# First cross-attention of a two-layer block rewritten: pipeline order, affine, value bias, key layout and context product

### What is the reference?

```python
def _ln(t, w, b):
    m = jnp.mean(t, axis=-1, keepdims=True)
    v = jnp.var(t, axis=-1, keepdims=True)
    return (t - m) * jax.lax.rsqrt(v + 1e-6) * w + b
def _attn(q, k, v):                      # 16 heads of 16
    p = softmax(einsum('bhqd,bhkd->bhqk', q, k) * 16 ** -0.5)
    return einsum('bhqk,bhkd->bhqd', p, v)

# _L0_xattn_ref(x, y): 64 context rows, the last 16 with weights of their own
q     = _ln((x @ Wq + bq).reshape(b, s1, H, HD), qn_w, qn_b)
k     = _ln(y_main @ Wk + bk, kn_w, kn_b);      v     = y_main @ Wv + bv       # interleaved per head
k_dca = _ln(..., kn_dca_w, kn_dca_b);           v_dca = ...                    # y_dca @ Wkv_dca + bkv_dca
ctx   = _attn(q, k, v) + _attn(q, k_dca, v_dca)
return ctx @ Wo + bo

x = x + _L0_xattn_ref(_layernorm(x), ctx_1024, ...)      # the part that is rewritten
x = x + _L0_ffn_ref(_layernorm(x), ...)
x = x + _L1_xattn_ref(_layernorm(x), ctx_1024, ...)
x = x + _L1_ffn_ref(_layernorm(x), ...)
```

### Which lines change?

- The steps are reordered. In step i: transposes and query/key projection of tile i+2, head norm, turned heads, values and scores of tile i+1, the whole softmax of tile i, probabilities turned, context and output of tile i-1. Buffers of the norm become two deep; the scores of a tile end its step on the tensor engine.
- Head norm: GpSimd's three Newton steps become one on VectorE (in a first guess of six operations) and two on GpSimd, and GpSimd, not VectorE, does the multiplication by the root. The affine part goes into ScalarE's copies of the turned heads (a scale and a bias for each partition, from `cols`).
- Turned heads are no longer padded to 32: four transposes for each tile in place of eight. Keys are written block-diagonal for pairs of heads, so that a score matmul covers two heads: 16 of 128 columns in place of 32 of 64.
- The value bias is folded into the output bias (`bo_bc`), the values are projected straight to the two halves of the block, and ScalarE copies them in place of VectorE's additions. The context comes out turned, which leaves out one copy and two transposes.
- ScalarE, not VectorE, normalises x. The maxima and their subtraction run over both score banks at once: two instructions each in place of four. One exponential in place of two.
- Removed lines stand in the listing above and are not repeated below. Loads at the start are reordered, with 13 small loads of parameter rows.

```diff
...
+        def first_guess(dve, base, half, total, y, tmp):
+            dve.tensor_scalar(half, total, 0.5 / HD0, 0.5 * QK_EPS, ALU.mult, ALU.add).then_inc(ln_steps, 1)
+            dve.wait_ge(ln_steps, base + 1)
+            dve.tensor_scalar(y.bitcast(U32), half.bitcast(U32), 1, None, ALU.logical_shift_right).then_inc(ln_steps, 1)
+            dve.wait_ge(ln_steps, base + 2)
+            dve.tensor_scalar(y.bitcast(U32), y.bitcast(U32), -1.0, RSQRT_MAGIC_HALF, ALU.mult, ALU.add).then_inc(ln_steps, 1)
+            dve.wait_ge(ln_steps, base + 3)
+            dve.tensor_tensor(tmp, y, y, ALU.mult).then_inc(ln_steps, 1)
+            dve.wait_ge(ln_steps, base + 4)
+            dve.scalar_tensor_tensor(tmp, tmp, -1.0, half, ALU.mult, ALU.mult).then_inc(ln_steps, 1)
+            dve.wait_ge(ln_steps, base + 5)
+            dve.scalar_tensor_tensor(y, tmp, 1.5, y, ALU.add, ALU.mult).then_inc(ln_steps, 1)
...
             def step(i, k):
...
                 t = i + 1
                 if live(t, NT):
+                    pool.wait_ge(ln_steps, LN_N * (t + 1))
+                    newton_steps(pool, NEWT_N * t, qk_rstd[:, t % 2, :], qk_half[:, t % 2, :], qk_tmp[:, t % 2, :])
+                    pool.wait_ge(newton, NEWT_N * (t + 1))
+                    after(pool, t_done, t)
+                    pool.tensor_tensor(qk_norm[:, :, :], qk_cent[:, t % 2, :, :],
+                                       qk_rstd[:, t % 2, :].unsqueeze(2).to_broadcast([P, 2 * H, HD0]), ALU.mult).then_inc(scaled, 1)
+                for c in chunks(i):
+                    pool.wait_ge(magic_steps, 2 * c + 2)
+                    part = slice(c * W_CHUNK, (c + 1) * W_CHUNK)
+                    pool.tensor_tensor(w0_raw[:, part], w0_raw[:, part], rnd[:, c % 2, :], ALU.add).then_inc(w0_steps, 1)
+                    if c != chunks(i)[-1]:
+                        rounded(c)
+                t = i
+                if live(t, NT):
+                    pool.wait_ge(inv_ready, t + 1)
+                    for seg, (lo, hi) in enumerate(((0, MAIN), (MAIN, S))):
+                        pool.tensor_tensor(prob[:, t % 2, :, lo:hi], prob[:, t % 2, :, lo:hi],
+                                           sinv[:, t % 2, seg, :].unsqueeze(2).to_broadcast([P, H, hi - lo]), ALU.mult).then_inc(prob_ready, 1)
+                for c in chunks(i)[-1:]:
+                    rounded(c)
+                if live(t, NT):
+                    if t == 0:
+                        pool.wait_ge(bo_ready, 1)
                     pool.wait_ge(xhat_ready, t + 1)
                     pool.tensor_tensor(x_sb[:, t, :], x_sb[:, t, :], bo_bc[:, :], ALU.add).then_inc(x_biased, 1)
...
             def step(i, k):
...
+                t = i + 1
+                if live(t, NT):
+                    dve.wait_ge(sq_ready, t + 1)
+                    after(dve, scaled, t - 1)
+                    dve.tensor_reduce(qk_mean[:, :], qk_sq[:, :, :], AX.X, ALU.add).then_inc(ln_steps, 1)
+                    dve.wait_ge(ln_steps, LN_N * t + 1)
+                    first_guess(dve, LN_N * t + 1, qk_half[:, t % 2, :], qk_mean[:, :], qk_rstd[:, t % 2, :], qk_tmp[:, t % 2, :])
+                t = i
+                both = banks[:, 5 * 512:7 * 512].rearrange("p (h s) -> p h s", s=S)
+                if live(t, NT):
+                    dve.wait_ge(s_group, GRP * (t + 1))
+                    after(dve, shifted, 2 * t)
+                    for seg, (lo, hi) in enumerate(((0, MAIN), (MAIN, S))):
+                        dve.tensor_reduce(smax[:, seg, :], both[:, :, lo:hi], AX.X, ALU.max).then_inc(max_ready, 1)
+                    dve.wait_ge(max_ready, 2 * (t + 1))
                     after(dve, pt_done, t - 1)
...
+                    for seg, (lo, hi) in enumerate(((0, MAIN), (MAIN, S))):
+                        dve.tensor_tensor(prob[:, t % 2, :, lo:hi], both[:, :, lo:hi],
+                                          smax[:, seg, :].unsqueeze(2).to_broadcast([P, H, hi - lo]), ALU.subtract).then_inc(shifted, 1)
...
+                if i == 0:
+                    dve.wait_ge(bo_done, 1)
+                    dve.wait_ge(bo_in, 16)
+                    dve.tensor_tensor(bo_bc[:, :], bank[4][:, 0:D], bo_bc[:, :], ALU.add).then_inc(bo_ready, 1)
+                if live(t, NT):
+                    dve.wait_ge(exp_ready, t + 1)
+                    dve.tensor_reduce(ssum[:, 0, :], prob[:, t % 2, :, 0:MAIN], AX.X, ALU.add).then_inc(sum_ready, 1)
+                    dve.tensor_reduce(ssum[:, 1, :], prob[:, t % 2, :, MAIN:S], AX.X, ALU.add).then_inc(sum_ready, 1)
...
+                t = i + 2
+                if live(t, NT):
                     dve.wait_ge(qk_done, t + 1)
...
+                    after(dve, scaled, t - 1)
+                    after(dve, sq_ready, t - 1)
+                    dve.tensor_tensor(qk_cent[:, t % 2, :, :].rearrange("p h d -> p (h d)"), bank[1][:, :],
                                       bqk[:, :, :].rearrange("p s n -> p (s n)"), ALU.add).then_inc(cent_ready, 1)
...
+                if i == NT - 1:
+                    for r in range(GT):
+                        normal(r, f_xhat, f_xhat_ready, fT_done)
+                    for n in range(2):
+                        lo_of(n, bank[n], fT_hi, fT_lo)
...
         def _(act):
...
+            act.dma_start(bqk[:, 0, :], A["L0_xattn_bq"].partition_broadcast(P)).then_inc(bias_in, 16)
+            key_bias(act, 0)
+            act.wait_ge(warm, 1)
+            act.activation(qk_tmp[:, 0, 0:1], qk_tmp[:, 1, 0:1], ACT.Exp).then_inc(warm, 1)
+            act.wait_ge(zeros, 1)
+            parameter_rows(act)
+            act.dma_start(bo_bc[:, :], A["L0_xattn_bo"].partition_broadcast(P)).then_inc(bo_in, 16)
+            def normalised(t):
+                after(act, xT_done, t - 1)
+                act.wait_ge(row_negated, 2 * rooted(0, t))
+                act.activation(a_xhat[:, t % 2, :], x_sb[:, t, :], ACT.Identity, scale=row_rstd[:, t, :], bias=row_neg[:, t, :]).then_inc(xhat_ready, 1)
+            normalised(0)
...
             def step(i, k):
...
+                t = i - 1
+                if live(t, NT):
+                    act.wait_ge(pt_done, t + 1)
+                    after(act, o_done, t)
+                    for half in range(2):
+                        act.activation(probT[:, 4 * half:4 * half + 4, :].rearrange("p c n -> p (c n)"), bank[3 + half][:, :], ACT.Copy).then_inc(pt_evac, 1)
...
                 if live(t, NT):
...
+                    act.activation(oT[:, :, :].rearrange("p k n -> p (k n)"), bank[7][:, 0:D], ACT.Copy).then_inc(o_evac, 1)
                 t = i
                 if live(t, NT):
...
+                    act.wait_ge(v_done, t + 1)
+                    after(act, o_done, t - 1)
+                    for odd in range(2):
+                        keys = slice(odd * S, (odd + 1) * S)
+                        act.activation(v_blk[keys, t % 2, :, :, odd * HD0:(odd + 1) * HD0],
+                                       bank[2][keys, 0:D].rearrange("p (b r d) -> p b r d", b=PER, d=HD0), ACT.Copy).then_inc(v_ready, 1)
                 if i == NT:
                     for n in range(2):
                         hi_of(n, bank[n], fT_done, fT_hi)
+                if live(t, NT):
+                    act.wait_ge(shifted, 2 * (t + 1))
+                    act.activation(prob[:, t % 2, :, :], prob[:, t % 2, :, :], ACT.Exp, scale=SCALE0).then_inc(exp_ready, 1)
+                if live(i + 3, NT):
+                    normalised(i + 3)
+                t = i + 1
+                if live(t, NT):
+                    if t == 0:
+                        act.wait_ge(cols_done, 1)
+                        act.activation(cols[:, :, :].rearrange("p k r -> p (k r)"), bank[4][:, 0:KD * PRM], ACT.Copy).then_inc(cols_ready, 1)
+                        act.wait_ge(cols_ready, 1)
+                    act.wait_ge(t_done, t + 1)
+                    after(act, s_group, GRP * t)
+                    act.activation(qT0[:, :, :].rearrange("p c n -> p (c n)"), bank[3][:, 0:D], ACT.Identity,
+                                   scale=cols[:, 0, 0:1], bias=cols[:, 0, 1:2]).then_inc(t_evac, 1)
+                    keys = bank[3][:, D:2 * D].rearrange("p (e s) -> p e s", s=S)
+                    for seg, (lo, hi) in enumerate(((0, MAIN), (MAIN, S))):
+                        for odd in range(2):
+                            r = key_row(seg, odd)
+                            act.activation(kT0s[:, :, odd, lo:hi], keys[:, :, lo:hi], ACT.Identity,
+                                           scale=cols[:, 0, r:r + 1], bias=cols[:, 0, r + 1:r + 2]).then_inc(t_evac, 1)
+                t = i + 2
+                if live(t, NT):
+                    act.wait_ge(cent_ready, t + 1)
+                    after(act, ln_steps, LN_N * (t - 1) + 1)
+                    act.activation(qk_sq[:, :, :], qk_cent[:, t % 2, :, :], ACT.Square).then_inc(sq_ready, 1)
...
             def step(i, k):
...
+                t = i - 1
+                if live(t, NT):
```

(191 more changed lines are left out.)

290 lines of the change are left out of this document (90 added, 200 removed).

### What did one profiled run look like?

The page is one execution under the profiler, slowest core; times in us unless marked ns, Lnnn a source line. Parts: engine busy times, 40 slices in busy tenths (PEclk is TensorE's granted clock), DMA queues, the critical chain, the costliest instruction groups (busy, mean ns, idle before and its releaser), DMA issues.

```text
span 825.2 us, 17495 instructions
## 1 busy us (share of the span) xinstructions
PE 726.9 (88%) x6256; PEld 595.1 (72%) x6256; DVE 605.6 (73%) x1407; ACT 461.3 (56%) x930; POOL 483.6 (59%) x752
## 2 busy tenths in 40 slices
PE   1688888888888999999999999999999999976774
PEld 1477677777777888778888888888888888764332
DVE  2689998997853688776776766766776766746997
ACT  0134443443415556776666666666666666647894
POOL 2587878878644777355565666666666664445300
PEclk9779999997958999999999999999999999999998
DMA  7400000013003100000000000000000000000001
GB/s 190 126 6 8 4 8 5 8 48 114 2 1 116 52 27 8 14 1 14 27 21 21 14 20 21 20 27 8 22 25 8 21 2 1 2 2 1 25 27 51
DMA packets 28231, 23.05 MB, mean 28 GB/s; under 512 B 7217, under 2 KB 26609, under 8 KB 28017
## 3 DMA queue, kind: packets, MB, share of 16 engines
q1 hardware_dynamic: 25712, 21.52, 8.5%
q10 hardware_dynamic: 2432, 0.42, 0.3%
HBM read 19.83 MB, written 2.10 MB: 27 GB/s over the span
## 4 chain that ended last, share of the span: by engine, by line
PE 61%; DVE 22%; issue 6%; POOL 5%; ACT 4%; DMA 1%; SPq 0%; DVEq 0%; ACTq 0%; POOLq 0%
PE banks L1546 11%; PE banks L1262 6%; PE banks L1264 5%; PE banks L1263 5%; PE banks L1625 4%; PE banks L1599 4%; PE banks L1591 4%; PE banks L1555 3%; PE banks L1423 3%; PE banks L1424 3%; PE banks L1402 3%; DVE a_xhat L720 2%; DVE h_sum L1026 2%; DVE hid L1029 2%; PE banks L1577 1%
## 5 line engine op out<-in xcount | busy, mean ns | idle before, releaser
L667 POOL TENSOR_TENSOR rstd<-var,minus_half 128x8 f32<-128x8 f32 x65 | 107.7, 1656 | 5.1
L643 POOL TENSOR_TENSOR pr<-pr,rstd 128x256 f32<-128x256 f32 x64 | 39.2, 613 | 80.1 <-DVE pr L976 80.1
L658 POOL TENSOR_TENSOR p_n<-pr,pinv 128x256 f32<-128x256 f32 x64 | 39.3, 613 | 79.5 <-DVE pinv L937 79.5
L1546 PE MATMUL banks<-m_hi,z_hi 128*128 128x256 f32 x256 | 74.5, 291 | 7.5 <-DVE z_lo L929 7.4
L1187 ACT ACTIVATE kT<-banks,gk_q 128x512 f32<-128x512 f32 x64 | 44.0, 688 | 51.5 <-PE banks L1555 51.5
L1546 PE MATMUL banks<-m_hi,z_lo 128*128 128x256 f32 x256 | 72.3, 283 | 0.0
L1546 PE MATMUL banks<-m_lo,z_hi 128*128 128x256 f32 x256 | 72.2, 282 | 0.0
L929 DVE TENSOR_TENSOR z_lo<-banks,z_hi 128x512 fp32r<-128x512 f32 x64 | 43.9, 686 | 31.0 <-ACT z_hi L1153 31.0
L972 DVE TENSOR_REDUCE pmax<-banks 128x4 f32<-128x256 f32 x64 | 27.0, 422 | 48.0 <-PE banks L1591 48.0
L956 DVE TENSOR_REDUCE sums<-q_sq 128x4 f32<-128x512 f32 x64 | 43.7, 683 | 25.2 <-ACT q_sq L1168 25.2
L1546 PEld LDWEIGHTS banks<-m_hi,z_hi 128*128 128x128 f32 x256 | 48.4, 189 | 17.3 <-DVE z_lo L929 15.7
(11 more groups left out here) (181 smaller groups left out, 2323.7 us busy)
## 6 DMA issues: line engine op xcount, KB each, us to landing
w_raw<-in_L_xattn_Wq SPq DMA_DIRECT2D x4, 512.0 KB, 7.1
wo_raw<-in_L_xattn_Wo SPq DMA_DIRECT2D x1, 2048.0 KB, 8.4
k_ctx<-in_ctx SPq DMA_DIRECT2D x16, 128.0 KB, 2.8
w_raw<-in_L_ffn_w_gating SPq DMA_DIRECT2D x16, 128.0 KB, 2.3
out_x<-x_sb SPq DMA_DIRECT2D x4, 512.0 KB, 3.0
x_sb<-in_x SPq DMA_DIRECT2D x1, 1536.0 KB, 12.2
a_ctx<-in_ctx SPq DMA_DIRECT2D x16, 64.0 KB, 1.8
w_raw<-in_L_xattn_Wk SPq DMA_DIRECT2D x2, 512.0 KB, 9.9
```

The costliest lines, as they stand in the source:

```text
L643: pool.tensor_tensor(pr[:, 1 - par, :, :], pr[:, 1 - par, :, :], rstd1[:, par, HC:2 * HC].unsqueeze(2).to_broadcast([P, HC, S]), ALU.mult) ...
L658: pool.tensor_tensor(p_n[:, 1 - par, :, :], pr[:, 1 - par, :, :], pinv[:, 1 - par, :].unsqueeze(2).to_broadcast([P, HC, S]), ALU.mult).the ...
L667: pool.tensor_tensor(rstd1[:, par, :], var1[:, :], minus_half[:, :].to_broadcast([P, 2 * HC]), ALU.pow).then_inc(root1, 1)
L1546: last = nc.tensor.matmul(bank[6][:, za * D:(za + 1) * D], z[:, odd, c, :], mm[:, h, :], start=w % NS == 0 and c == 0 and m == 0, stop=w % ...
```

### How fast was the old version?

| | |
|---|---|
| time, median of 3 runs | 821.16 us (820.94 to 822.77) |
| profiled execution: its own time, its span | 826.99 us, 825.2 us |
| busy, share of the span | PE 726.9 us (88%), VectorE 605.6 us (73%), GpSimd 483.6 us (59%), ScalarE 461.3 us (56%) |
| first attention: first scores, last scores, last output | start 36.4 us, start 234.4 us, end 254.8 us |

### What was predicted before the run?

The prediction took VectorE to bound the first attention before (12.48 us a tile) and the tensor engine after (10.6 us). Its sum was 821.2 - 27 - 5 - 3 = about 786 us; it predicted 785 us, range 770 to 798.

### What happened to the run time?

Change in run time: -5.8%.

The kernel after takes 774.57 us (median, 771.60 to 776.57) against 821.50 us before: ratio 0.9424, 95% interval 0.9389 to 0.9458, so about 47 us less. The profiled execution took 776.57 us and its span is 774.7 us, against 826.99 and 825.2 us.

A forecast was written before the change was run, and what follows sets the result against it.

The forecast's parts named there:

- VectorE sets the pace before, busy 58 of 62 us: First attention, kernel before: VectorE sets the 12.48 us a tile, busy 58.17 of 62.40 us, 11.6 us a tile.
- The change takes 3.7 us of VectorE's work a tile: First attention: VectorE loses normalising x (1.5 us a tile), value bias (1.15) and the norm's multiplication (1.1), gaining 0.4 us.
- 8.3 us were forecast to remain on VectorE: First attention, kernel after: VectorE's remaining work, some 8.3 us a tile, below the tensor engine's 9.8 us.
- The tensor engine keeps 9.8 us and then sets a pace of 10.6 us: First attention: fewer transposes leave 9.8 of 10.8 us; with short waits for ScalarE's copies, 10.6 us a tile.
- 27 us in 14 steps: First attention's steady steps: about 1.9 us saved in each of some 14, 27 us in all.
- 5 us at the end, 3 us at the start: First attention: 5 us from an output beside the last softmax; 3 us from the first tile's shorter norm.
- FFNs and second attention keep their length: After the first attention: the FFNs and the second attention start earlier and keep their length.
- The way to the other side: First attention: in-order chain from scores through softmax to transposes closes into one 13 us step, 825 us; slower given 0.04.

### Why the time was forecast rightly and the limit wrongly

The main cause: GpSimd's share of the head norm became shorter, and before it sat in both limits of the first attention. One was VectorE's queue, 12.48 us a step without a wait for another engine. The other, 0.1 us behind, was a loop through the head norm, which ran from one tile's head transposes over ScalarE's copies and squares, VectorE's sums and GpSimd's Newton steps and affine part to the next tile's transposes. Relieving VectorE alone gained nothing (823.2 us). Cutting GpSimd's share alone in the kernel before (two Newton steps for three, no multiplication by the norm's weight) took it to 797.5 us, 23 of the 47 us: the loop lost that work, and VectorE's instructions became shorter with less of GpSimd beside them. The rest could not be had with the tensor engine's old work: with VectorE relieved besides, the steps stopped at 10.98 us with the tensor engine busy for 97% of them, and the kernel at 795.6 us. The rewrite cut the tensor engine's work as well, from 10.8 to 7.9 us a tile, and its steps take 9.9 us.

Step by step:

- **VectorE sets the pace before, busy 58 of 62 us: half of it, and the main error.** Its queue was full, but the loop through the head norm took 12.3 us beside it. With 2.7 us a step taken from VectorE (normalising and value copies given to ScalarE, the value bias left out) the kernel before took 823.2 us, ratio 1.0022 (1.0002 to 1.0043). The prediction had read the end of that loop, the tensor engine's wait of 5.9 us in four tiles for GpSimd's affine output, and did not follow it back. Nor was the queue's length VectorE's own work alone: with less work on GpSimd, normalising x, multiplying by the root and rounding a weight piece went from 1,665 to 963, from 1,200 to 680 and from 699 to 294 ns.
- **The change takes 3.7 us of VectorE's work a tile (normalising x, the value bias, the multiplication by the root): they did leave it, but that was not what paid first.** It was needed in the end: with normalising and value copies put back on VectorE in the kernel after, the step was 11.07 us, VectorE busy for 96% of it, and the time 13 us longer. 8.3 us were forecast to remain on VectorE; 9.4 us did, and 8.0 us with a third Newton step on GpSimd, which moved GpSimd's work to other moments.
- **The tensor engine keeps 9.8 us and then sets a pace of 10.6 us: mis-sized, and again one of two limits.** It keeps 7.9 us; the sum left out that the context, the values and the scores became shorter too, not only the transposes. With 1.9 us of waits for ScalarE (4.1 and 3.4 us in four steps) its loop is 9.6 to 9.8 us, beside 9.9 us of the head-norm loop. Both bind: 2.0 us more of tensor work cost 25 us, a third Newton step 7.6 us. Leaving the maxima out, 1.4 us a tile less for VectorE, gained nothing (773.7 us).
- **27 us in 14 steps: mis-sized.** From first to last scores 42.3 us were gained. The steps became 2.6 us shorter, not 1.9, and over the whole loop the gain was larger still, as the steps average 198.0/15 = 13.2 us before and 155.7/15 = 10.4 us after.
- **5 us at the end, 3 us at the start: 2.6 and 5.3 us**, so by luck the two errors cancelled.
- **FFNs and second attention keep their length: right**, 570.4 and 569.9 us.
- **The way to the other side, that the in-order chain of softmax and head norm closes into one step of 13 us: half of it came.** The head norm's loop did close from tile to tile, without the softmax, but the rewrite shortened it from 12.3 to 9.9 us.

That the time lay inside the range was luck in good part: the limits lay close together, and the saved VectorE time that was thought to pay came with a GpSimd cut that did.

What stays open: how much the new order of the steps is worth by itself. It was not tried alone; the 21 us between the kernel before with VectorE relieved and GpSimd's share cut (795.6 us) and the kernel after (774.6 us) hold the tensor engine's shorter work, the order, and 1.8 us of start together. Whether VectorE's relief adds anything to the cut of GpSimd's share in the kernel before (795.6 against 797.5 us) is inside the intervals, though the steps are 10.98 and 11.45 us. How the 23 us divide between the shorter loop and VectorE's shorter instructions is not shown either, as one edit shortens both.

### What carries over to other kernels?

In a pipeline over several in-order engines, look for the loop that leads from one tile's instruction to the same instruction of the next tile, and add its durations; if the sum equals the step, no engine has to be full for it to be the limit. An engine that is busy all the time is only a candidate: take work from it alone before believing it. When the limits lie within some per cent of each other, a rewrite pays only as far as it shortens all of them.

### What did the runs show of the hardware?

Some of VectorE's instructions that work from SBUF to SBUF became longer beside GpSimd's work: rounding a weight piece took 699 ns in the kernel before and 294 ns with GpSimd's share of the head norm cut there, and the shift of the first guess 0.67 us in the kernel after, where it ended with GpSimd's own instruction, and 0.19 us in a step where GpSimd was idle. The reductions kept their time, from PSUM (maxima 542 and 543 ns) and from SBUF (softmax sums 953 ns in both kernels). In the kernel after VectorE was busy for 9.4 us a step, and with a third Newton step on GpSimd, which gives VectorE no instruction more, for 23.94/3 = 8.0 us. The Trainium skill, page "SBUF — State Buffer", section "Who interferes with whom", says that VectorE and GpSimd share one pair of SBUF ports under an exclusive lock, wanted by VectorE in a two-port mode or, against a GpSimd instruction that reads SBUF, with two inputs in SBUF, and that the second to come is blocked. The rows agree: the multiplication by the root (680 to 1,200 ns) has two SBUF inputs, the others that grew have one SBUF input and an SBUF output, and the reductions did not grow.

ScalarE's copy of a 128x256 block took 390 ns without and 566 ns with a scale and a bias for each partition.
